# A new order of the steps in a two-layer graph attention kernel on one core

### Which function is being tuned?

```python
def _L0(item_embs, entity_embs, adj, W, a):          # layer 0
    Wh = item_embs @ W; We = entity_embs @ W
    scores = (Wh @ a1)[:, None] + (We @ a2)[None, :]
    e = jnp.where(scores > 0, scores, 0.2 * scores)
    e = jnp.where(adj > 0, e, NEG_BIG)
    attention = jax.nn.softmax(e, axis=1)
    return jax.nn.elu(attention @ entity_embs + item_embs)

def _L1(h, adj, W, a):                               # layer 1
    Wh = h @ W
    e = (Wh @ a1)[:, None] + (Wh @ a2)[None, :]
    e = jax.nn.leaky_relu(e, negative_slope=0.2)
    scores = jnp.where(adj > 0, e, NEG_INF)
    return jax.nn.elu(jax.nn.softmax(scores, axis=1) @ Wh)

h = jnp.maximum(_layernorm(x), 0.0)
x = x + _L0(h, entity_embs, adj, W0, a0)
h = jnp.maximum(_layernorm(x), 0.0)
x = x + _L1(h, adj, W1, a1)
```

### What was edited?

In the stream, each engine gets its pieces of a step in a new order. VectorE has the row maximum of group v-3 before the key selection of v-1, and the rows of v-3 at the end of the same step in place of the next one. TensorE has the probabilities and values of v-3 ahead of the offsets, all three key pieces ahead of the scores, and the ten matmuls that nobody reads are gone from the step. ScalarE follows. The tail is rewritten: the pieces of a group follow one another more closely, the table piece of the first four groups is scaled at its beginning, and the early gather of layer 1 for group 0 goes ahead of the last gather of layer 0. At the start, x is loaded from SyncE's queue behind the small inputs, and GpSimd waits for the small inputs and the entities before it asks for the first tile. In the first step of layer 1 the row maximum goes ahead of the next group's masked scores.

```diff
--- before.py
+++ after.py
@@ -349,6 +349,7 @@
             sp.dma_start(W1e[:, 0:F], W1[:, :]).then_inc(in_small, 16)
             for c in range(2):
                 sp.dma_start(a1s[:, 1 - c:2 - c], a1[c * F:(c + 1) * F, :]).then_inc(in_small, 16)
+            sp.dma_start(xs[:, :, :], x_v).then_inc(in_x, 16)
 
             for n, (q0, q1) in enumerate(TABLE_PIECES):
                 sp.wait_ge(v1_scaled, n + 1)
@@ -364,6 +365,9 @@
         AHEAD = 3
 
         def load_tile(pool, n):
+            if n == 0:
+                pool.wait_ge(in_small, 128)
+                pool.wait_ge(in_ent, 16)
             if n == AHEAD:
 
                 pool.wait_ge(in_x, 16)
@@ -396,14 +400,19 @@
                     if n == first_gather:
                         pool.wait_ge(tab_out, 16)
                     gather_first(pool, (n - first_gather) // GT)
-            for q in range((TILES - first_gather - 1) // GT + 1, GROUPS):
+            for q in range((TILES - first_gather - 1) // GT + 1, GROUPS - 1):
                 gather_first(pool, q)
 
-            pool.wait_ge(piece_out[0], 16)
-            for q in range(GROUPS):
+            def gather_early(q):
 
                 pool.wait_ge(nv_done[0], q + 1)
                 gather(1, q, range(GT), early_in, N // 2)
+
+            pool.wait_ge(piece_out[0], 16)
+            gather_early(0)
+            gather_first(pool, GROUPS - 1)
+            for q in range(1, GROUPS):
+                gather_early(q)
             for n in range(1, len(TABLE_PIECES)):
                 pool.wait_ge(piece_out[n], 16)
             for q in range(GROUPS):
@@ -526,67 +535,63 @@
 
             def step(v, k):
                 tile_codes(v, 0)
-                if has(v, LAG_B):
-
-                    pe.wait_ge(keys_copied, v * len(PIECES))
-                    keep_busy_wide(4)
-                tile_codes(v, 1)
+                if has(v, LAG_R):
+                    pe_probs(pe, 0, v - LAG_R)
                 if has(v, LAG_H):
                     hidden_t(v - LAG_H)
                     hidden_w(v - LAG_H)
+                if has(v, LAG_R):
+                    pe_values(pe, 0, v - LAG_R, rows(v - LAG_R))
                 if has(v, LAG_B):
                     offsets(v - LAG_B)
-                if has(v, LAG_R):
-                    pe_probs(pe, 0, v - LAG_R)
+                tile_codes(v, 1)
+                if isinstance(v, int) and v == 1:
+                    value_sums(1)
+                tile_codes(v, 2)
                 if has(v, LAG_B):
                     entry_list(v - LAG_B)
-                tile_codes(v, 2)
-                if isinstance(v, int) and v == 1:
-                    value_sums(1)
-                if has(v, LAG_R):
-                    pe_values(pe, 0, v - LAG_R, rows(v - LAG_R))
-                    keep_busy(6)
                 tile_codes(v, 3)
-                key_piece(v, 0)
+                for n in range(len(PIECES)):
+                    key_piece(v, n)
                 if has(v, LAG_T):
                     pe_scores(pe, 0, v - LAG_T)
-                key_piece(v, 1)
-                key_piece(v, 2)
 
             rolled(pe, 0, GROUPS, step, 4)
 
             g = GROUPS
+            def waiting(done):
+
+                pe.wait_ge(v1_copied, done)
+                keep_busy_wide(4)
+
+            pe_probs(pe, 0, g - 3)
             hidden_t(g - 4)
             hidden_w(g - 4)
+            pe_values(pe, 0, g - 3, rows(g - 3))
+            waiting(g - 3)
             offsets(g - 1)
             entry_list(g - 1)
-            pe_probs(pe, 0, g - 3)
-            pe_values(pe, 0, g - 3, rows(g - 3))
-            pe.wait_ge(v1_copied, g - 3)
-            keep_busy_wide(8)
             pe_scores(pe, 0, g - 2)
-            keep_busy_wide(8)
+            hidden_t(g - 3)
             pe_probs(pe, 0, g - 2)
-
-            pe.wait_ge(pt_ready[0], g - 1)
-            pe_scores(pe, 0, g - 1)
-            keep_busy_wide(2)
-            hidden_t(g - 3)
+            hidden_w(g - 3)
 
             pe.wait_ge(neg_ready[0], g - 2)
             pe_values(pe, 0, g - 2, rows(g - 2))
-            hidden_w(g - 3)
+            waiting(g - 2)
 
             pe.wait_ge(over_ready, 1)
             nc.tensor.matmul(flags_row, over[:, 1:2], ident, start=True, stop=True).then_inc(overT_ready, 1)
+            pe_scores(pe, 0, g - 1)
+            hidden_t(g - 2)
+            hidden_w(g - 2)
             pe_probs(pe, 0, g - 1)
             pe.wait_ge(neg_ready[0], g - 1)
             pe_values(pe, 0, g - 1, rows(g - 1))
-            for q in (g - 2, g - 1):
-                pe.wait_ge(v1_copied, q)
-                keep_busy_wide(2 if q == g - 2 else 8)
-                hidden_t(q)
-                hidden_w(q)
+            waiting(g - 1)
+            waiting(g - 1)
+            hidden_t(g - 1)
+            hidden_w(g - 1)
             pe.wait_ge(flag_ready, 1)
             value_sums(2)
             keep_busy_wide(32)
@@ -654,7 +659,6 @@
         def _(act):
 
             act.dma_start(emb, ent_v).then_inc(in_ent, 16)
-            act.dma_start(xs[:, :, :], x_v).then_inc(in_x, 16)
             act.wait_ge(in_ent, 16)
             nc.scalar.copy(V[0][:, :, 0:F], emb).then_inc(emb_copied, 1)
 
@@ -701,53 +705,52 @@
 
             def step(v, k):
                 copy_codes(v, 0)
-                copy_codes(v, 1)
-                if isinstance(v, int) and v == 1:
-                    hidden_tiles()
-                if has(v, LAG_H):
-                    act_center(v - LAG_H)
-                    copy_hidden(v - LAG_H)
-                    copy_values(v - LAG_H)
                 if has(v, LAG_R):
                     act_exps(act, 0, v - LAG_R)
                     act_probs(act, 0, v - LAG_R)
-                copy_codes(v, 2)
-                if isinstance(v, int) and v == 2:
-
-                    act.wait_ge(scores0_ready, 1)
+                if has(v, LAG_H):
+                    copy_hidden(v - LAG_H)
+                    copy_values(v - LAG_H)
+                if isinstance(v, int) and v == 1:
+                    hidden_tiles()
+                copy_codes(v, 1)
                 if isinstance(v, int) and v == 1:
                     act.wait_ge(sum_ready, 1)
                     nc.scalar.copy(sumV[0][:, :], column_sums).then_inc(sum_copied, 1)
-                copy_codes(v, 3)
+                copy_codes(v, 2)
+                if isinstance(v, int) and v == 2:
+
+                    act.wait_ge(scores0_ready, 1)
                 if has(v, LAG_R):
                     act_elu(act, 0, v - LAG_R)
-                copy_keys(v, 0)
-                copy_keys(v, 1)
-                copy_keys(v, 2)
+                copy_codes(v, 3)
+                for n in range(len(PIECES)):
+                    copy_keys(v, n)
                 if has(v, LAG_T):
                     act_relu(act, 0, v - LAG_T)
+                if has(v, LAG_R):
+                    act_center(v - LAG_R)
 
             rolled(act, 0, GROUPS, step, 4)
             g = GROUPS
-            act_center(g - 4)
+            act_exps(act, 0, g - 3)
+            act_probs(act, 0, g - 3)
             copy_hidden(g - 4)
             copy_values(g - 4)
-            act_exps(act, 0, g - 3)
-            act_probs(act, 0, g - 3)
+            act_elu(act, 0, g - 3)
+            act_center(g - 3)
             act_relu(act, 0, g - 2)
-            act_elu(act, 0, g - 3)
+            copy_hidden(g - 3)
             act_exps(act, 0, g - 2)
             act_probs(act, 0, g - 2)
-            act_center(g - 3)
-            act_relu(act, 0, g - 1)
-            copy_hidden(g - 3)
-            act_exps(act, 0, g - 1)
             copy_values(g - 3)
-            act_probs(act, 0, g - 1)
             act_elu(act, 0, g - 2)
             act_center(g - 2)
+            act_relu(act, 0, g - 1)
             copy_hidden(g - 2)
             copy_values(g - 2)
+            act_exps(act, 0, g - 1)
+            act_probs(act, 0, g - 1)
             act_elu(act, 0, g - 1)
             act_center(g - 1)
             copy_hidden(g - 1)
@@ -1063,59 +1066,55 @@
 
             def step(v, k):
                 tile_edges(v, 0, k)
-                if has(v, LAG_H):
-                    dve_rows(dve, 0, v - LAG_H, k)
-                if isinstance(v, int) and v == 1:
-
-                    best_keys(0)
+                if has(v, LAG_R):
+                    if isinstance(v, int) and v == LAG_R:
+
+                        dve.wait_ge(sum_copied, 1)
+                        dve.wait_ge(hidden_ready, 1)
+                    dve_guards(dve, 0, v - LAG_R, 1 - k)
+                if has(v, LAG_B):
+                    best_keys(v - LAG_B)
                 tile_edges(v, 1, k)
-                if has(v, LAG_B) and not (isinstance(v, int) and v == 1):
-                    best_keys(v - LAG_B)
-                if has(v, LAG_R):
-                    dve_guards(dve, 0, v - LAG_R, 1 - k)
                 if has(v, LAG_B):
                     places(v - LAG_B)
                 tile_edges(v, 2, k)
```

(67 more changed lines are left out.)

### Where does the old version spend its time?

One profiled execution on the slowest core, in us unless ns is written; L12 is line 12 of the kernel. 1 busy time (PEld: TensorE's weight loads), 2 busy tenths in 40 slices (PEclk: granted clock), 3 DMA queues, 4 the chain that ended last, 5 costly groups with the idle time before them and its releaser, 6 DMA issues.

```text
span 500.4 us, 7142 instructions
## 1 busy us (share of the span) xinstructions
PE 291.8 (58%) x2364; PEld 230.0 (46%) x2364; DVE 285.2 (57%) x998; ACT 155.1 (31%) x375; POOL 174.7 (35%) x184
## 2 busy tenths in 40 slices
PE   0025416565866879669787375615758500799891
PEld 0014315363755757458565263514434300678771
DVE  0089579496858758678585477103542230188952
ACT  2001131112326154161451434422401110377770
POOL 2021101736280540823406027774327776000000
PEclk9999855557787676875858678655659855599997
DMA  8979991299969659398001004110211111000000
GB/s 234 215 137 252 212 219 37 36 211 182 216 117 208 131 94 218 61 175 172 16 0 19 6 7 67 25 28 16 35 28 28 25 27 24 0 12 10 22 22 24
DMA packets 19570, 44.65 MB, mean 89 GB/s; under 512 B 11730, under 2 KB 12754, under 8 KB 15188
## 3 DMA queue, kind: packets, MB, share of 16 engines
q0 software_dynamic: 9216, 38.43, 39.3%
q10 hardware_dynamic: 5552, 4.23, 2.8%
q1 hardware_dynamic: 4772, 1.62, 1.7%
HBM read 74.61 MB, written 3.21 MB: 156 GB/s over the span
## 4 chain that ended last, share of the span: by engine, by line
PE 34%; DVE 22%; another core or an unknown queue 14%; issue 13%; ACT 9%; DMA 4%; SPq 1%; ACTq 1%; DVEq 0%
PE sums L438 8%; PE kbank L507 6%; PE work L421 4%; DMA a1s<-in_L_gnn_a_dram 4%; PE work L430 3%; PE low L475 3%; ACT attn L623 3%; DVE slots L970 3%; DVE attn L839 2%; PE kbank L504 2%; DVE edges L960 2%; ACT keys L679 2%; PE low L491 1%; ACT attn L637 1%
## 5 line engine op out<-in xcount | busy, mean ns | idle before, releaser
L359 POOL DMA_INDIRECT Vrows<-value_table,idx_all x144 | 152.5, 1059 | 158.6 <-DVE idx_all L1038 96.7
L438 PE MATMUL sums<-Vrows,attn 128*128 (+1 forms) x384 | 56.4, 314 | 37.4 <-ACT attn L637 36.5
L438 PEld LDWEIGHTS sums<-Vrows,attn 128*128 128x128 f32 x384 | 54.4, 228 | 42.0 <-ACT attn L637 36.1
L376 POOL DMA_DIRECT2D A<-in_adj_dram x32 | 21.4, 693 | 89.1 <-DMA A<-in_adj_dram 64.5
L670 ACT COPY codes<-low 128x320 f32<-128x320 f32 x32 | 13.3, 433 | 120.8 <-PE low L475 85.4
L450 PE MATMUL kbank<-before 128*128 128x512 bf16 x176 | 49.3, 421 | 0.5 <-issue 0.5
L623 ACT ACTIVATE attn<-work,s 128x384 f32<-128x384 f32 x64 | 31.9, 585 | 49.9 <-remote 19.4
L475 PE MATMUL low<-code_w,edges 128*128 128x10 bf16 x1024 | 33.1, 168 | 23.5 <-DVE edges L960 16.2
L475 PEld LDWEIGHTS low<-code_w,edges 128*128 128x128 bf16 x1024 | 32.8, 102 | 29.6 <-DVE edges L960 17.6
L970 DVE MAX8 slots<-keys 128x8 f32<-128x64 f32 x160 | 21.1, 211 | 38.8 <-ACT keys L679 38.8
L960 DVE TENSOR_SCALAR edges<-A 128x4096 bf16<-128x4096 bf16 x32 | 39.4, 1238 | 1.5 <-DMA A<-in_adj_dram 0.4
(11 more groups left out here) (164 smaller groups left out, 433.3 us busy)
## 6 DMA issues: line engine op xcount, KB each, us to landing
A<-in_adj_dram POOLq DMA_DIRECT2D x32, 1024.0 KB, 12.6
Vrows<-value_table,idx_all POOLq DMA_INDIRECT x144
value_table<-V ACTq DMA_DIRECT2D x1, 1056.0 KB, 14.0
attn<-n_L_gnn_entity_embs_dram ACTq DMA_DIRECT2D x1, 1024.0 KB, 7.7
out_dram<-out_tiles ACTq DMA_DIRECT2D x8, 128.0 KB, 2.0
value_table<-V SPq DMA_DIRECT2D x1, 528.0 KB
value_table<-V SPq DMA_DIRECT2D x2, 264.0 KB, 4.1
cst<-const_tables_dram SPq DMA_DIRECT2D x1, 483.0 KB
```

Source lines behind the costliest of these rows:

```text
L359: nc.gpsimd.indirect_dma_start(out=Vrows[:, q, c, :], out_offset=None, in_=tab[L][0:reach, :], in_offset=bass.IndirectOffsetOnAxis(ap=idx_ ...
L438: last = nc.tensor.matmul(nps[:, t, :], PT[:, c * GT + t, :], got[:, min(c * GT + t, OWN * GT), :], start=(c == 0), stop=(c == CH - 1))
```

### How fast was the old version?

| | us |
|---|---|
| median of 3 runs (lowest, highest) | 502.96 (502.25, 503.13) |
| the profiled execution's own time | 502.25 |
| its span in the profile | 500.4 |
| busy: PE, DVE, POOL, ACT | 291.8, 285.2, 174.7, 155.1 |
| first and last comparison of a tile on DVE start at | 35.6, 259.2 |
| the column sums of layer 1 are copied at | 371.2 |

### Did it help?

The edit cost 5.0% of the run time.

The changed kernel takes 531.22 us (median of 12 runs), against 507.68 us of the kernel before in 12 runs beside it. The ratio is 1.050, with a 95% interval of 1.045 to 1.056. It is slower by 5%, where 468 us and a gain had been forecast. Executions of one kernel differ by up to 4%, so each ratio with an interval takes only those within 1.5% of the fastest of their kernel while a median takes all, and the profile of the changed kernel with its old tail is of the slowest of its six executions (515.6 us).

The account below looks back on a forecast made before the run. VectorE was taken to set the stream's pace, held up by TensorE's order rather than its speed. 503 - 17 (stream) - 8 (start) - 10 (tail) = 468 us, 8 times in 10 between 446 and 489; faster 0.92.

Parts of the forecast that it names:

- three gains: Stream 17 us, start 8 us, tail 10 us, taken from 503 us to reach 468 us.
- The wait for keys: In the stream, VectorE's 34.5 us in seven waits for keys: about half, 17 us, expected back.
- TensorE's speed: In the stream, TensorE's speed was claimed not to end a step; its order does, as keys come after values and fillers.
- two stretches of the old order: In the stream, stretches of about 32 us at clocks 0.82 and 0.66 with VectorE work of 23.64 and 22.48 us.
- The strongest way to a slower kernel: Without fillers TensorE's clock falls: six stream steps 2 to 3 us longer, tail waits half longer, start lost; about 520 us.
- The start: First comparison, at 35.57 us, some 12 us earlier; the later adjacency gives part back, so 8 us stay.
- The tail: Finishing one group before the next, with one group of early gathers moved ahead, may shorten its waits by 10 us.
- the two waits: In the tail, VectorE's waits of 10.41 and 18.19 us behind the last gathered rows, with no releaser on the core shown.

### Why was the prediction wrong?

The prediction expected 468 us from three gains: 17 us in the stream by letting VectorE do the row maximum while it waits for keys, 8 us at the start, 10 us in the tail. The kernel takes 531 us where before takes 508, 5% more. The main cause is the new order of a step: put alone into the kernel before, with the fillers (matmuls whose results nobody reads) out in both, it makes five steps take 177.0 instead of 147.2 us, 30 us more, and the spans of the two profiled executions 24 us longer. By the ratios to the kernel before, 1.011 and 0.989, the order costs 2.3%, some 12 us. The second cause is the new tail, in the time of the whole kernel as large or larger: with the old one back, the changed kernel takes 511.6 us, 19.6 us less.

**The wait for keys (forecast: half of 34.5 us comes back).** It came back almost whole, 34.5 us to 3.6 us, and the step grew by 6 us. The step of the argument that failed is that a wait filled on VectorE is time gained. VectorE's waits were the end of a chain that ran through TensorE and ScalarE, and the new order made that chain longer. The row maximum has a supplier of its own, ScalarE's relu of TensorE's scores, and the new order puts these last in the step: all keys first, then scores. And it puts the row maximum first in the next step, with TensorE's probabilities and values behind it and the offsets behind those. So VectorE waits twice, for the relu and for the offsets. One step of the changed kernel can be read in the timelines; first VectorE's, with what each wait ended on:

```profile
179.98 0.56 DVE L842 CUSTOM_DVE_ANT_0 attn<-work,attn 128x384 f32<-128x384 f32 x1 [5.80 <-ACT attn L628]
...
196.69 0.16 DVE L996 COPY kept<-low 128x1 f32<-128x1 f32 x1 [6.85 <-PE low L492]
...
202.36 1.22 DVE L963 TENSOR_SCALAR edges<-A 128x4096 bf16<-128x4096 bf16 x1
...
218.16 0.56 DVE L842 CUSTOM_DVE_ANT_0 attn<-work,attn 128x384 f32<-128x384 f32 x1 [5.47 <-issue]
```

and TensorE's in the same step (probabilities, hidden rows, values, offsets, then the last codes, keys and scores):

```profile
183.64 3.70 PE L439 MATMUL work<-cst,attn 128*128 128x128 f32 x12 [5.15 <-ACT attn L635]
187.13 1.06 PE L525 MATMUL sums<-cst,h 128*64 128x128 f32 x4
188.94 1.97 PE L533 MATMUL kbank<-W1e,h1T 64*128 64x66 f32 x8 [0.75 <-ACT h1T L692]
190.83 5.39 PE L447 MATMUL sums<-Vrows,attn 128*128 x24
196.01 0.21 PE L491 MATMUL low<-cntb,before 128*128 128x1 bf16 x1
196.09 0.57 PE L492 MATMUL low<-cnt,same_half 128*128 128x1 f32 x2
...
203.63 1.02 PE L484 MATMUL low<-code_w,edges 128*128 128x10 bf16 x32 [2.36 <-DVE edges L963]
205.17 0.60 PE L513 MATMUL kbank<-place_w,ones 2*128 2x512 bf16 x1 [0.52 <-ACT codes L674]
...
213.07 2.77 PE L430 MATMUL work<-cst,attn 128*128 128x128 f32 x12
```

Row maximum to 182.1, exponentials, probabilities from 183.64, values to 196.2, offsets, lists, the fourth comparison at 202.36, codes, keys from 205.17, scores to 215.8, relu to 218.0, row maximum again at 218.16: a ring through three engines, with nearly nothing beside it, 38.2 us long. (Between the relu and the exponentials ScalarE also centres the rows of a group, until 182.06, beside the row maximum, so the row maximum is not the only piece that closes the ring there.) The offsets need only the key selection, which ends at 188.7; they wait some 7 us for values that they don't use. In the old order they stand ahead of the probabilities and the values.

**TensorE's speed (forecast: it does not end a step).** The ground for it was that two stretches of the old order, at clocks of 0.82 and 0.66, both take about 32 us. That ground doesn't hold, and the trace of the kernel before shows it. In the chain of work that ends the step from 149.20 to 182.05 us (start, length, piece), TensorE's values, six fillers and last codes follow one another without a gap, ahead of the keys that VectorE waits for:

```profile
164.25 5.22 PE sums L438 x24
169.48 2.56 PE work L445 x6
172.04 1.60 PE low L475 x32
```

In the next step the clock is 0.79 and the values take 2.87 us, but ScalarE stands 8.37 us before it copies the last codes, 4 us of them after TensorE has made them, for a reason that the profile doesn't show:

```profile
205.93 0.42 ACT L670 COPY codes<-low 128x320 f32<-128x320 f32 x1 [8.37 <-remote]
```

So the equal lengths hide what TensorE's speed is worth. With the fillers out of the old order the granted clock averages 0.72 of full speed as before, and five steps take 147.2 instead of 155.7 us: TensorE's work was on the path there already. In the new order more of it is, values of 5.39 us and keys of 8.1 us among it. With ten fillers a step put back into the changed kernel, its five steps take 186.7 instead of 179.3 us.

The clock of 0.50 comes with the new order, also under the old start and tail. By the page "TensorE: Matmul & The Clock Gate" of the Trainium skill, section "What's actually happening", the array runs at one of two rates, the lower when it has been idle. The trace agrees as far as it goes: 0.50 in steps in which TensorE waits 5.15 us for the exponentials, among others; but an old step at 0.79 has a wait of 4.50 us too, so what brings the clock down is not shown. Nor is the clock's share of the 38 us measured by itself, so order and clock stand as one cause. It may be large: nearly the same matmuls (x220 and x227) keep TensorE busy for 27.0 us in a step at 0.50 and for 21.2 us in a step of the old order without fillers at 0.70, and with the new order alone a step in which they take 24.7 us is 2.4 us shorter than the next, in which they take 27.0 us.

The strongest way to a slower kernel that was named, the fillers gone and the clock down with them, had the right symptom and the wrong cause. Its sum doesn't come out either: 2 to 3 us in each of six steps and half of the 28.6 us that VectorE stands in the tail, on top of 503 us, give 529 to 535 us and not about 520. That this comes near the measured 531 us is luck.

**The start (forecast: 8 us stay).** Right in the sum. In the changed kernel the first comparison comes 16.6 us earlier, not some 12, and more is given back. With the new start alone in the kernel before, the first key selection comes 8.2 us earlier and the last 7.5 us, and the span is 7.9 us shorter; the medians, 499.8 against 511.8 us, differ by 12 us.

**The tail (forecast: 10 us gained, the least certain term).** The wrong sign: from the seventh key selection to the end of layer 0 it costs 16.2 us, and with the old tail back this stretch falls from 135.7 to 119.7 us, against 119.5 before. Two things lie in it; their shares were not measured one by one. The new tail puts the scaling of a table piece (3.9 us) and the row maximum, with its wait (5.3 us), ahead of the last key selection, and TensorE's values ahead of the offsets (VectorE waits 6.52 us for them, against 0.65 us). So the last gathers of layer 0 begin at 316.1 us, and at 305.3 us with the old tail in the same kernel. And a wait without a releaser on the core, 31.5 us here and 18.2 us before, ends 4.9 and 4.5 us after GpSimd has issued its burst of gathers. The old tail has the last group's masked scores and their transposition ahead of that point; the new one finishes the group before it first and has the whole chain of the last group behind: 37 us from the end of the wait to the last reduction, against 27 us from the end of the long wait (27.85 us) with the old tail back. The prediction saw the two waits and hoped that they would shrink. It did not ask what ends them. With the early gathers held back in the kernel before, the 18.2 us wait vanished and layer 0 ended 25 us earlier, but 42.4 us of the same kind came up in layer 1, where the gathers then were, and the kernel was 3.2% slower (1.5 to 4.9%).

The sum by the spans of the traces: start -8, fillers -5 (495.2 against 500.4), order +24 (519.2 against 495.2), tail +17 (530.5 against 513.8) gives +28; the spans differ by 30.1. Each span is that of one execution, and executions of one kernel lie up to 18 us apart, so a term is good to several us and the remaining 2 us say nothing.

### What carries over to other kernels?

Before moving a piece into another's wait, look at who supplies the piece itself, and where its supplier stands in its own engine's order; then follow one full round of the pipeline through all engines, as this pipeline was bound by its longest ring (38.2 us), not by its busiest engine (27.0 us of it) or by its largest wait. Two stretches of equal length at different clocks don't clear an engine: follow the chain that ends each of them. Short matmuls that open a long chain on another engine (here offsets of under 1 us) belong ahead of long ones that wait for data. When a wait shows no releaser, try what moves it before a tail is rewritten around it.

### What did the runs show of the hardware?

While GpSimd issues indirect gathers back to back (one each 1.25 us), the other engines can stand for 18 to 42 us in a wait for which the profile shows no releaser on the core, until 2 to 5 us after the last one: VectorE goes on at 344.63 us with the burst ended at 340.17 (before), at 357.04 with 352.13 (changed), and at 426.90 with 424.69 (early gathers held back). Moving the gathers moved the waits. In the changed kernel the values that VectorE reads after the 31.5 us wait were done at 337.2 us, 20 us before it goes on. And in the kernel with the early gathers held back, 24 fillers of TensorE that wait for no data fall into GpSimd's burst. TensorE's timeline has 19 of them in 5.80 us, and the last five one by one, 2.8 us apart; the last two are

```profile
403.09 0.59 PE L450 MATMUL kbank<-before 128*128 128x512 bf16 x1 [2.21 <-issue]
405.89 0.59 PE L450 MATMUL kbank<-before 128*128 128x512 bf16 x1 [2.21 <-issue]
```

So here the instructions themselves come late, not their data. What holds them up was not tried. The page "Runtime: NRT & Kernel Launch" of the Trainium skill, section "Instruction fetch mechanics", says that each engine fetches its instructions in blocks by a DMA queue of its own, mostly hidden. A late fetch would fit, but the trace of the changed kernel has no packet of an instruction queue between 312 and 378 us, around the 31.5 us wait, so it isn't shown.

Ten matmuls a step whose results nobody reads did not hold the granted clock up in the old order: 0.72 over three steps with them and without them.
